# Graph attention on eight cores: the low halves of three groups of weights made by GpSimd instead of VectorE

### Which function is being tuned?

```python
h = x @ W
e = leaky_relu((h @ a_src)[:, None] + (h @ a_dst)[None, :], 0.2)
valid = (adj > 0) & (h.sum(axis=1) != 0)[None, :]
att = where(valid, softmax(where(valid, e, -1e9), axis=1), 0.0)
L, top = valid.sum(axis=1), att.max(axis=1)
attention = where(att >= 1e-4, att, 0.0) * L[:, None]
attention = where((top > 1e-4)[:, None], attention, 0.0)
out = layernorm(x + elu(h + attention @ h))      # x: 8192 x 128, adj: 8192 x 8192 int32
```

### Which lines change?

GpSimd makes the low halves of WB and WD of groups 5, 6 and 7, as soon as their products are there and ahead of its subtraction of 1 from x. TensorE waits for these on a semaphore of their own. VectorE's schedule moves: the products of group 7 go from step 21 to steps 17 and 18, and it takes one test each of steps 18, 19 and 20 from ScalarE.

```diff
+LOWS_ON_POOL = (5, 6, 7)
-UNITS = {..., 15: 15, 16: 16, 17: 17,
-         18: 19, 19: 20, 20: 20, 21: 22, 22: 23, 23: 24}
-DVE_TESTS = {30: 2, 26: 3, 33: 2, 39: 1, ...}
+UNITS = {..., 15: 15, 16: 16, 17: 17, 18: 18}
+DVE_TESTS = {18: 1, 19: 1, 20: 1, 30: 2, 26: 3, 33: 2, 39: 1, ...}
...
+        low_pool = sem("low_pool")
...
-                if n < 2:
+                if n < 2 and g in LOWS_ON_POOL:
+                    pe.wait_ge(low_pool, LOWS_ON_POOL.index(g) + 1)
+                elif n < 2:
                     pe.wait_ge(low_made, g + 1)
...
                          for unit in (() if i in PRODUCTS_ON_ACT else (product_of_d, product_of_b)) +
-                         (low_of_b, low_of_d)]
+                         (() if i in LOWS_ON_POOL else (low_of_b, low_of_d))]
...
+            def low_halves(i):
+
+                on_act = sum(j <= i for j in PRODUCTS_ON_ACT)
+                if i in PRODUCTS_ON_ACT:
+                    pool.wait_ge(prod_act, 2 * on_act)
+                else:
+                    pool.wait_ge(prod_dve, i + 1 - on_act)
+                for E, parts in ((WB, WB_parts), (WD, WD_parts)):
+                    group = slice(i * CH, (i + 1) * CH)
+                    last = gp.tensor_tensor(parts[:, group, :, LOW], E[:, group, :], parts[:, group, :, HIGH],
+                                            ALU.subtract)
+                last.then_inc(low_pool, 1)
...
+            for i in LOWS_ON_POOL:
+                low_halves(i)
             x_minus_one()
```

More of the change, by code:

```diff
@@ L57 @@
 PRODUCTS_ON_ACT = (3, 4, 5, 6)
+LOWS_ON_POOL = (5, 6, 7)
 ACT_PRODUCTS_EARLY = ((3, 0), (3, 1), (4, 0), (4, 1), (5, 0))
 ACT_HALVES_AFTER = {16: ((5, 1), (6, 0)), 17: ((6, 1),)}
-UNITS = {3: 2, 4: 4, 5: 5, 6: 6, 7: 8, 8: 10, 9: 10, 10: 10, 11: 11, 12: 12, 13: 13, 14: 13, 15: 15, 16: 16, 17: 17,
-         18: 19, 19: 20, 20: 20, 21: 22, 22: 23, 23: 24}
-DVE_TESTS = {30: 2, 26: 3, 33: 2, 39: 1, 25: 1, 23: 1, 22: 1, 35: 1, 32: 1, 31: 1, 43: 1}
+UNITS = {3: 2, 4: 4, 5: 5, 6: 6, 7: 8, 8: 10, 9: 10, 10: 10, 11: 11, 12: 12, 13: 13, 14: 13, 15: 15, 16: 16, 17: 17, 18: 18}
+DVE_TESTS = {18: 1, 19: 1, 20: 1, 30: 2, 26: 3, 33: 2, 39: 1, 25: 1, 23: 1, 22: 1, 35: 1, 32: 1, 31: 1, 43: 1}
 COPY_ACC_CHUNKS = (1, 5)
```

### What does the profiler show before the change?

One profiled execution on the slowest core, in us unless ns is written; L12 is line 12 of the kernel. 1 busy time (PEld: TensorE's weight loads), 2 busy tenths in 40 slices (PEclk: granted clock), 3 DMA queues, 4 the chain that ended last, 5 costly groups with the idle time before them and its releaser, 6 DMA issues. The chain is left out here.

```text
span 224.1 us, 4424 instructions; the slowest of 8 cores (221.2 to 224.1 us)
## 1 busy us (share of the span) xinstructions
PE 169.3 (76%) x1702; PEld 136.0 (61%) x1702; DVE 170.7 (76%) x330; ACT 184.3 (82%) x436; POOL 20.6 (9%) x31
## 2 busy tenths in 40 slices
PE   0689921613225379959999999999999999999970
PEld 0479920201102147737888778877888898988850
DVE  0025799899999999799999999999986942456333
ACT  2069969999999999699999999889878998569310
POOL 6000020000000000700000000024002100031001
PEclk9999995555555558988999999999999999999998
DMA  2999999999999999965555572000000000000000
GB/s 54 302 327 328 335 337 338 319 347 342 351 338 333 317 323 318 324 238 189 193 186 187 197 285 85 3 1 3 23 4 0 26 0 0 4 0 25 1 0 23
DMA packets 8628, 39.27 MB, mean 175 GB/s; under 512 B 928, under 2 KB 3360, under 8 KB 4512
## 3 DMA queue, kind: packets, MB, share of 16 engines
q1 hardware_dynamic: 8608, 39.00, 51.8%
HBM read 38.47 MB, written 0.52 MB: 174 GB/s over the span
## 5 line engine op out<-in xcount | busy, mean ns | idle before, releaser
L521 ACT ACTIVATE tested<-banks,sdz 128x256 fp8e4<-128x256 f32 (+1 forms) x241 | 114.9, 709 | 0.0
L457 PE MATMUL banks<-T,WB 128*128 128x256 fp8e4 x512 | 64.5, 282 | 2.9 <-DVE T L690 2.8
L457 PE MATMUL banks<-T,WD 128*128 128x256 fp8e4 x512 | 61.8, 274 | 0.0
L457 PEld LDWEIGHTS banks<-T,WB 128*128 128x128 bf16 x512 | 50.1, 101 | 14.4 <-issue 6.2
L457 PEld LDWEIGHTS banks<-T,WD 128*128 128x128 bf16 x512 | 50.5, 99 | 6.3
L690 DVE SCALAR_TENSOR_TENSOR T<-C,tested 128x512 uint32<-128x512 uint32 x64 | 41.7, 693 | 15.9 <-ACT tested L521 15.7
L521 ACT ACTIVATE C<-banks,sdz 128x256 fp8e4<-128x256 f32 (+1 forms) x104 | 43.4, 730 | 11.1 <-DVE sdz L630 11.1
L422 PE MATMUL banks<-C,WE 128*32 128x256 fp8e5 (+1 forms) x512 | 25.6, 336 | 31.0 <-DVE C L675 21.8
L422 PEld LDWEIGHTS banks<-C,WE 128*32 128x32 bf16 x512 | 12.8, 110 | 41.8 <-DVE C L675 27.2
L642 DVE TENSOR_SCALAR V<-xT_all 128x2048 uint8<-128x2048 int32 x17 | 21.0, 1233 | 0.0
L405 PEld LDWEIGHTS banks<-W_wide,xT_all 128*128 128x128 f32 x128 | 17.5, 218 | 3.1 <-issue 1.8
(11 more groups left out here) (88 smaller groups left out, 101.7 us busy)
## 6 DMA issues: line engine op xcount, KB each, us to landing
xT_all<-adj SPq DMA_DIRECT2D x17, 1024.0 KB, 10.4
adj<-adj SPq DMA_DIRECT2D x15, 1024.0 KB, 12.9
xT_all<-xT SPq DMA_DIRECT2D x7, 512.0 KB, 10.3
xT_all<-xT SPq DMA_DIRECT2D x2, 256.0 KB, 5.7
xN<-x SPq DMA_DIRECT2D x1, 512.0 KB, 13.4
out<-xN SPq DMA_DIRECT2D x4, 128.0 KB, 2.2
E<-WT SPq DMA_DIRECT2D x1, 64.0 KB, 2.0
W_wide<-W SPq DMA_DIRECT2D x1, 64.0 KB, 3.7
```

What stands on the lines that cost most here:

```text
L457: last = nc.tensor.matmul(acc_of(n, side), weights[:, k, :, part], chunk(masks[:, m % RT, :], c).bitcast(fp8), start=(first and c == 0 and ...
L521: return nc.scalar.activation(dst, src, ACT.Relu, scale=BIG, bias=dbig[:, k:k + 1], saturate=False)
```

### What were the times without the change?

| | |
|---|---|
| median of 3 runs | 225.79 us (224.63 to 225.91) |
| the profiled execution | 225.93 us |
| its span, slowest core (core 0) | 224.1 us; the others 221.2 to 221.9 us |
| TensorE busy | 169.3 us (76%) |
| ScalarE busy | 184.3 us (82%) |
| VectorE busy | 170.7 us (76%) |
| GpSimd busy | 20.6 us (9%) |
| low halves on VectorE (L716, L720) | 8 + 8 instructions, mean 1320 and 1336 ns |
| mask conversion on VectorE (L642) | 32 instructions, mean 1233 and 1230 ns |

### What was predicted before the run?

TensorE was taken to bound the kernel from about 97 us on, with only the work added before that on the path. The terms +0.5 +0.5 -0.5 gave +0.5 us, 226.3 us, range 224.4 to 228.8.

### Faster or slower?

Slower: a run takes 3.7% more time than it did.

| | before | after |
|---|---|---|
| median time | 225.85 us (4 runs, 224.63 to 225.95) | 234.18 us (4 runs, 233.32 to 235.44) |
| ratio | | 1.0367, 95% interval 1.0326 to 1.0407 |
| span by core | 221.2 to 224.1 us | 228.0 to 231.5 us |
| VectorE busy | 170.7 us | 173.6 us |
| GpSimd busy | 20.6 us | 42.5 us |

The change makes the kernel 3.7% slower. VectorE lost six subtractions of 1.33 us and took on three tests of 0.48 us, some 6.6 us less work by the lengths of the rows, and yet its busy time rose by 2.9 us: its other instructions have grown by up to 9.5 us (a little less, since neighbouring rows overlap). The slices of the page show where: in slices 17 to 20 TensorE reads 5 3 8 5, where it read 9 5 9 9 before, and that is where GpSimd has its new work.

A forecast was written before the change was run, and what follows sets the result against it.

The forecast's parts named there:

- what GpSimd costs VectorE: Ahead of 97 us, two or three VectorE instructions like the mask conversion (1.42 for 1.23 us) lengthen, adding about 0.5 us.
- the sum: Whole kernel: +0.5 us added test, +0.5 us VectorE beside GpSimd, -0.5 us fewer mask waits, together +0.5 us.
- relief: VectorE behind about 96 us: net 6.6 us less work, but only mask waits behind 100 us, at most about 1 us, can go.
- The price of the added test: Step 18's test on VectorE, ahead of block 1's row factors, adds 0.5 us to the threshold for which TensorE waits.
- GpSimd's own time: GpSimd from 82 us: 2.9 to 6.5 us per 128x1024 subtraction, group 7 ready at 110 to 122 us, needed at 129 us.
- the way to slower that I had named: Halves take 9 us beside VectorE, group 7 after 136 us, TensorE stands some 7 us: about 231 us; over 1% slower, chance 0.18.

### Why was the prediction wrong?

I forecast 226.3 us, within 224.4 to 228.8; the kernel took 234.18 us where it had taken 225.85.

**The main cause.** GpSimd's six subtractions of 128x1024 elements hold up VectorE's instructions, each until the GpSimd instruction is through, and VectorE at that time makes what TensorE waits for. With these instructions cut to one column and everything else of the change kept, the kernel took 223.91 us (ratio 0.9897). With six instructions of the same size put into the old kernel, which was otherwise left alone, it took 234.65 us (1.0379, against 1.0367 for the change itself).

**The failed step: what GpSimd costs VectorE.** I had taken it from the old trace, where a mask conversion took 1.42 instead of 1.23 us beside GpSimd's subtraction of 1 from x, and had booked 0.5 us for "two or three such instructions". A row of another GpSimd instruction, a short one with one operand (1.1 us for 128x256), was no measure for instructions of two operands that last 2 us. Between 92 and 99 us the conversion took 2.91 us, a test 2.11 instead of 0.48, a multiplication of 128x2 numbers 1.59 instead of 0.16, and the combination of masks 0.82 instead of 0.69: 1.69 + 1.63 + 1.43 + 0.13 = 4.9 us, all ahead of the row factors of block 1. TensorE's wait for the threshold made from them rose from 1.7 to 6.4 us. With the subtractions of groups 5 and 6 alone left whole, the time was 5.1 us over that with none.

**The second stop was not in the sum at all.** Behind 97 us the sum had only relief for VectorE, and no price for what GpSimd does there. Group 7's two subtractions start when VectorE has made its product, at 107.5 us, the moment it begins the next cuts; these took 4.67 us for 1.29, and TensorE waited 3.2 us. With group 7's subtractions alone left whole, the time was 2.9 us over that with none. Added to the 223.91 us with none whole, the two parts give 231.9 us; the change took 234.2. The rest, 2.3 us, is not settled. A lower TensorE clock in and behind the stops may hold some of it: before, 0.73 of full speed was granted from 100 to 105 us and 1.00 from 105 to 120; after, 0.50 (the lower of its two levels, 1.2 GHz) from 100 to 105, behind a stretch in which TensorE was busy for 0.91 of 5.00 us, then 0.91 from 105 to 110, 0.77 from 110 to 115 and 0.88 from 115 to 120.

**The price of the added test was right, that of the relief too small.** The test took 0.48 us ahead of the row factors, as said, when GpSimd had no long work. For the relief I had booked 0.5 us, 1 us at most; with GpSimd's subtractions cut to one column the kernel gained 1.0% over the old one, some 2 us (223.91 against 225.95), the test included. Its trace shows about half of that: TensorE was busy for all of 60.00 us from 100 to 160 us (59.09 before), and with the subtraction of 1 from x moved away from the row factors the conversion and a small multiplication there took 1.22 and 0.15 us for 1.42 and 0.37, which pays for the test. The other half is not placed.

**GpSimd's own time came out in sum by luck, and did not matter.** I had estimated 2.9 to 6.5 us for one low half and group 7 ready at 110 to 122 us; these terms themselves give 107 (two halves of 2.9 us from 101) to 121 us (six of 6.5 us from 82). It was ready at 111.7 us, but no half was within its estimate: five took 1.9 to 2.9 us and the first 10.31 us, and group 7's began at 107.5 and not at 101 us, since VectorE made its product late. TensorE never waited for a low half. So the way to slower that I had named, GpSimd too late for group 7, did not happen; that its time, 231 us, was the nearer one is chance. I looked at what GpSimd gets, and not at what it takes.

**Moving the work to a later place did not help.** With GpSimd held back until block 1's threshold was copied, the kernel still took 233.73 us (1.03 of the old one): the wait for the threshold was 1.6 us, and the longest wait for cuts 7.0 us. VectorE was busy for 100% and 94% of the stretches from 105 to 110 and 110 to 115 us, so what GpSimd held there came off it. Other places were not tried.

**Reading or writing.** With the subtractions replaced by zero fills of the same area, twice over, the kernel took 227.3 us (1.0051). The cuts then took 1.29 us a pair, as if alone, and of the long instructions only one-operand conversions and tests were held (2.38 for 1.22 us, 1.54 for 0.48). The Trainium skill, page "SBUF — State Buffer", section "Who interferes with whom", states that whoever issues first has the pair of ports that the two engines share "for the whole instruction; the other **fully blocks**". The durations agree: in the changed kernel the three held instructions between 92 and 99 us ended 1.1, 0.3 and 0.0 us behind the end of a GpSimd instruction, which is at most their own length (1.22, 0.48 and 0.16 us).

### What carries over to other kernels?

GpSimd is no free second VectorE: before work is moved to it, look whether VectorE has pauses there, and book for each long GpSimd instruction that reads SBUF (the on-chip memory) most of its length against VectorE, on whichever chain VectorE is then in: here GpSimd rows of 1.9 to 2.9 us made VectorE's instructions 1.4 to 1.7 us longer each. 8.0 us of subtractions were taken off VectorE, and 8.6 us came back as stretched instructions (busy 173.6 us, against 165.0 us with GpSimd's subtractions cut to one column). An engine's "busy" does not show it; compare the duration of the same instruction by its line, shape by shape, before and after (1.22 to 2.91, 0.16 to 1.59 us), and lay its ends beside those of the other engine.

### What did the runs show of the hardware that was not expected?

- GpSimd can be kept out for long. A subtraction of 128x1 elements, 0.19 us by itself, took 8.63 us, through some nine VectorE instructions without a pause; it ended only with VectorE's first pause, about 1.3 us, at 90 us. The whole-sized one took 10.31 us for the same reason.
- Once GpSimd is in, it is turn and turn about: with its work held back until the threshold was copied, its six instructions from 97 to 112 us made six VectorE instructions 1.4 to 1.7 us longer each, and in the changed kernel one on 128x2 numbers went from 0.16 to 1.59 us. In the changed kernel the loss was much the same, 1.43, 1.63 and 1.69 us, for VectorE instructions of 0.16, 0.48 and 1.22 us, so it goes by GpSimd's instruction and not by VectorE's. Whether many short GpSimd instructions would cost less was not tried.
